# Splitting the biases on ScalarE and VectorE, and three smaller moves, in a post-norm transformer block

## Chip, cores and metric

One Trainium2 chip, eight NeuronCores, one launch. Each core computes 512 of the 4096 tokens (half of one batch row) on its own; the cores exchange nothing. The metric is the device time of the slowest core in microseconds. A profile is one execution of the whole program; its pages are those of the slowest core, and every other core can be asked for too.

## The reference

x has 4 batch rows of 1024 tokens with 256 features. Attention has 16 heads of 16 features. In blocks of 128 tokens a query sees its own block and block 0, and the queries of block 0 see all keys. Then a mixture of 64 routed experts (8 per token, hidden size 64) and 2 shared ones (hidden size 512):

```
qkv  = x @ w_qkv.T + b_qkv
attn = softmax(q*scale @ k.T + mask) @ v            # per head
x    = layernorm(x + attn @ w_out.T + b_out)
p    = softmax(x @ router_w + router_b); tw, ti = top_k(p, 8); tw /= sum(tw)
y    = sum_e  gate_e * (silu(x @ w1_e + b1_e) @ w2_e + b2_e)      # 64 experts
     + sum_s  (silu(x @ sw1_s + sb1_s) @ sw2_s + sb2_s)           # 2 shared
out  = layernorm(x + y)
```

## The kernel before

Everything is float32 in and out. Products run in float16 pairs: a scaled value is split into a high part (a cast by ScalarE) and a low part (the rest, by VectorE with one scalar-tensor-tensor instruction), and PE adds high*high, low*high and high*low. Each engine has one program in a fixed order, with semaphores between the engines; nothing is scheduled at run time.

**Start.** SP issues the loads (`INPUT_LOADS`, line 307): query and key weights of features 0 to 127, x of these features for all 1024 keys, the same two for features 128 to 255, and the value and output weights. ScalarE makes high parts in eight steps (`input_high`), VectorE low parts (`input_low`); steps 6 and 7 are the value and output weights. Behind the second load, and after VectorE has zeroed `braw`, SP loads two rows of biases (1344 columns: 768 of q, k and v, 256 of the output, 64 of the router, 256 of the shared experts). GpSimd splits them (`split_bias`, three instructions for each of two column ranges). PE computes six projections into six PSUM banks (`projection`, `bias_product`): keys twice and queries, for each half of the features. ScalarE and VectorE write their high and low parts (`qk_high`, `qk_low`; order keys, keys, queries, keys, keys, queries). Small splits of the router's weights and of b2 (`small_lows`) come ahead of `qk_low` on VectorE and ahead of `qk_high` on ScalarE. DMAs then stack the parts by quad of four heads (`stack_keys`, `stack_queries`; groups 0 and 1 are quad 0, group 2 quad 1, group 3 quads 2 and 3), from the queues of SP, GpSimd and ScalarE. ScalarE's share, the queries of group 2, stands in its program behind `values(0)`, its copy of the first four half-blocks of values out of PSUM. SP also loads the first two groups of expert weights (`graw`) between input loads and stacks. GpSimd, after its bias steps and its stack loads, splits expert weights for the first six of ten groups.

**Attention.** For each quad, PE computes twelve products for row maxima into a ring of three PSUM banks, two per step, and VectorE reduces each (`maximum`, line 642). Then the maxima are transposed (`rows`, line 990), VectorE turns them into rows (`max_rows`), and PE computes scores in six steps per quad (`scores`), with the maxima subtracted by a product. ScalarE takes the exponential (line 492), PE sums the values (`sum_values`, line 1046). A list (`VALUES_AFTER`) says behind how many maxima each of the sixteen half-value products is done; the first six entries are 0. A finished quad's sums are copied to `oacc` by ScalarE (line 500), transposed back (`output_back`, line 997), and normalised by VectorE (`normalize`). `BACK_STEP` and `FEATURE_STEP` place these in the sequence of the score steps: quad 0 at step 10, quad 1 at 16, quad 2 at 22, the features of quads 0 and 1 (`features`, `attention_halves`) at 18. Behind the last maxima the ring has only one bank, 7. The last quad follows by itself (line 1114).

**Output projection and first norm.** PE projects four tiles of 128 tokens, half of the features at a time. `last_features_low` makes the low part of the last features, in two halves of tokens; VectorE does `bn_stats`, ScalarE the square root.

**Experts.** 40 chunks of 128 hidden rows, 8 shared and 32 routed. A chunk is six 128x512 products up, silu on ScalarE, for routed chunks the gate on VectorE (line 756), high and low parts, and twelve 128x256 products down. The gate of a routed chunk is 128 rows of which each 64 are the same. For the first `PE_GATES` = 8 routed chunks, PE makes them by a product with a selector (`gate_rows_of`, line 1187). For the others, the gates go to memory (`gate_rows`) and come back spread over the partitions: one pair of DMAs of 512 KB each per four chunks, into four buffers (`spread`), lines 370 to 383.

## Time and profile before

| | us |
|---|---|
| timed runs shown | 196.74 and 212.72 (median 204.73) |
| the profiled execution | 194.96 |
| its span on the slowest core (4), first to last instruction | 193.2 |
| spans of the eight cores | 191.3 to 193.2 |
| PE busy | 173.5 (90%) |
| VectorE busy | 128.5 (67%) |
| ScalarE busy | 108.1 (56%) |
| GpSimd busy | 75.4 (39%) |

Times in the profile are counted from the first instruction of the span. "Busy" is time inside instructions; a matmul counts from start to its modelled end, so that a busy PE is not PE at its peak. The span is 1.8 us shorter than the time of the execution.

### The profile page before, as it was taken

To read this page: it belongs to the slowest core of one execution; us is meant where nothing else is said; L and a number is where in the kernel's file an instruction comes from. 1 tells how busy PE (TensorE), PEld (TensorE's weight loads), DVE (VectorE), ACT (ScalarE), POOL (GpSimd) and SP (SyncE) were. 2 spreads that over 40 slices of the span, in tenths; PEclk is the share of its full clock that TensorE was granted. 3 is DMA by queue.
4 is the path that set the end of the run, shared out by engine and by line. 5 is a ranking of instruction groups with operands and counts; after the bars stand their busy time and mean duration, and the time that the engine had idled before them with its cause. 6 is when DMAs were issued, how large, how long until landed. Compare 5 with 4: busy or idle time off the path is not lost.

```text
span 193.2 us, 4650 instructions; the slowest of 8 cores (191.3 to 193.2 us)
## 1 busy us (share of the span) xinstructions
PE 173.5 (90%) x1924; PEld 115.8 (60%) x1924; DVE 128.5 (67%) x251; ACT 108.1 (56%) x171; POOL 75.4 (39%) x100
## 2 busy tenths in 40 slices
PE   4799887886989898899999999999999999999990
PEld 1244664554555577676766666666656666666780
DVE  6499799895888316697354465897788444555473
ACT  3256331855575665599464566677676444444542
POOL 8197899999999999940000000000000000000000
PEclk9999999999999999999999999999999999999999
DMA  6897493055132232314013999926918000000003
GB/s 101 246 358 242 106 276 84 3 214 183 46 134 92 90 134 76 144 27 193 0 27 129 214 213 213 274 66 220 202 46 174 0 3 0 0 0 3 0 0 109
DMA packets 7916, 22.42 MB, mean 116 GB/s; under 512 B 1076, under 2 KB 1940, under 8 KB 6616
## 3 DMA queue, kind: packets, MB, share of 16 engines
q1 hardware_dynamic: 6552, 14.95, 30.5%
q0 software_dynamic: 1200, 6.98, 10.7%
q8 instruction: 15, 0.25, 0.5%
q10 hardware_dynamic: 144, 0.20, 0.5%
q14 instruction: 5, 0.04, 0.1%
HBM read 19.11 MB, written 0.66 MB: 102 GB/s over the span
## 4 chain that ended last, share of the span: by engine, by line
PE 70%; DVE 17%; DMA 5%; issue 4%; ACT 3%; DVEq 0%; SPq 0%; ACTq 0%
PE ps L875 55%; DVE mx L642 6%; PE ps L1046 4%; DMA xk<-x_keys 4%; DVE xl L609 3%; PE ps L978 2%; DVE wal L609 2%; DVE gx L642 1%; PE ps L1021 1%; PE ps L1033 1%; DMA qs<-xk 1%; PE ps L1187 1%; DVE rows L658 1%; PE ps L981 1%; ACT L519 1%
## 5 line engine op out<-in xcount | busy, mean ns | idle before, releaser
L875 PE MATMUL ps<-gh,probs 128*128 128x256 f16 x320 | 54.4, 273 | 0.0
L875 PE MATMUL ps<-xh,gh 128*128 128x512 f16 (+1 forms) x172 | 47.8, 364 | 0.7 <-ACT xh L504 0.7
L535 ACT ACTIVATE wa<-ps,bcol 128x512 f32<-128x512 f32 x40 | 27.3, 686 | 34.1 <-PE ps L875 34.1
L875 PE MATMUL ps<-gl,probs 128*128 128x256 f16 x160 | 43.6, 273 | 0.0
L875 PEld LDWEIGHTS ps<-gh,probs 128*128 128x128 f16 x320 | 31.3, 98 | 11.3
L492 ACT ACTIVATE probs<-ps 128x1024 f32<-128x1024 f32 (+1 forms) x24 | 22.4, 954 | 11.3 <-PE ps L1033 11.1
L433 POOL TENSOR_TENSOR gl<-graw,gh 128x512 f16<-128x512 f32 x24 | 27.0, 1149 | 0.0
L875 PE MATMUL ps<-xh,gl 128*128 128x512 f16 (+1 forms) x86 | 24.3, 364 | 0.0
L642 DVE TENSOR_REDUCE mx<-ps 128x2 f32<-128x512 f32 x32 | 20.4, 685 | 4.6 <-PE ps L978 4.2
L875 PEld LDWEIGHTS ps<-xh,gh 128*128 128x128 f16 x172 | 16.6, 98 | 11.2 <-ACT xh L504 1.2
L761 DVE TENSOR_TENSOR probs<-xk,probs 128x512 f16<-128x512 f32 x32 | 21.9, 684 | 0.1
L546 ACT ACTIVATE probs<-xk 128x512 f16<-128x512 f32 x32 | 19.9, 623 | 3.2 <-DVE xk L756 3.2
L875 PEld LDWEIGHTS ps<-gl,probs 128*128 128x128 f16 x160 | 15.7, 98 | 1.8
L425 POOL TENSOR_SCALAR graw<-graw 128x512 f32<-128x512 f32 x24 | 14.1, 615 | 0.4 <-DMA graw<-w_ffn 0.2
L1046 PE MATMUL ps<-probs,vs 128*17 128x64 f32 (+2 forms) x352 | 12.2, 274 | 2.1 <-issue 1.5
L428 POOL TENSOR_SCALAR gh<-graw 128x512 f16<-128x512 f32 x24 | 14.1, 609 | 0.0
L875 PEld LDWEIGHTS ps<-xh,gl 128*128 128x128 f16 x86 | 8.4, 98 | 8.8
L756 DVE TENSOR_TENSOR xk<-wa,ps 128x512 f32<-128x512 f32 x8 | 5.5, 688 | 11.9 <-PE ps L1187 11.9
L770 DVE SCALAR_TENSOR_TENSOR gl<-graw,gh 128x512 f16<-128x512 f32 x16 | 10.9, 683 | 0.0
L756 DVE TENSOR_TENSOR xk<-wa,last_spread 128x512 f32<-128x512 f32 x8 | 5.5, 692 | 8.1 <-ACT wa L535 8.1
L756 DVE TENSOR_TENSOR xk<-wa,ks 128x512 f32<-128x512 f32 x8 | 5.5, 690 | 7.5 <-ACT wa L535 7.5
L558 ACT ACTIVATE gh<-graw 128x512 f16<-128x512 f32 x16 | 9.9, 616 | 0.0
(159 smaller groups left out, 265.1 us busy)
## 6 DMA issues: line engine op xcount, KB each, us to landing
graw<-w_ffn POOLq DMA_DIRECT2D x6, 1024.0 KB, 6.0
graw<-w_ffn SPq DMA_DIRECT2D x4, 1024.0 KB, 9.2
qs<-gate_rows SPq DMA_DIRECT2D x4, 512.0 KB, 7.4
last_spread<-gate_rows SPq DMA_DIRECT2D x4, 512.0 KB, 9.1
ks<-gate_rows SPq DMA_DIRECT2D x4, 512.0 KB, 17.0
xk<-x_keys SPq DMA_DIRECT2D x2, 512.0 KB, 7.4
wa<-w_attn SPq DMA_DIRECT2D x2, 256.0 KB, 5.0
wa<-w_attn SPq DMA_DIRECT2D x1, 512.0 KB, 7.6
```

The lines of the kernel that those rows point to most:

```text
L425: pool.tensor_scalar(src[:, cols], src[:, cols], SW, 1.0, ALU.mult, ALU.mult).then_inc(s_split, 1)
L428: pool.tensor_scalar(high[:, cols], src[:, cols], 1.0, 1.0, ALU.mult, ALU.mult).then_inc(s_split, 1)
L433: pool.tensor_tensor(low[:, cols], src[:, cols], high[:, cols], ALU.subtract).then_inc(s_split, 1)
L492: act.activation(probs[unit % 2][:, 2 * c:2 * c + 2, 0:w], ps[:, score_bank(n, 0):score_bank(n, 0) + 2, 0:w], ACT.Exp, scale=HD**-0.5 / SQ ...
L535: act.activation(hs[c % 4], ps[:, c % U_BANKS, :], ACT.Silu, bias=bcol[:, c:c + 1], scale=1.0 / (SX * SW)).then_inc(s_silu, 1)
L546: act.activation(hh[c % 4], hc[c % 4], ACT.Copy).then_inc(s_hh, 1)
L642: dve.reduce_max(dst, src, axis=AX.X).then_inc(s_free, 1)
L756: dve.tensor_tensor(hc[c % 4], hs[c % 4], gates, ALU.mult).then_inc(s_hc, 1)
L761: dve.tensor_tensor(hl[c % 4], hc[c % 4], hh[c % 4], ALU.subtract).then_inc(s_hl, 1)
L770: dve.scalar_tensor_tensor(low, raw, SW, high, ALU.mult, ALU.subtract).then_inc(s_wlow, 1)
L875: last = pe.matmul(dst, s, m, start=start and n == 0, stop=stop and n == len(terms) - 1, skip_group_check=skip)
L1046: last = pe.matmul(ps[32 * g:32 * g + HD + 1, SUMS, dst:dst + w], vs[:, i, 4 * q + g, :], probs[unit % 2][:, g, src:src + w], start=u == 0 ...
```

## The change

- **Biases.** GpSimd's bias steps go. ScalarE makes the high parts with one copy, VectorE the low parts with one scalar-tensor-tensor on partitions 64 to 127, in two column ranges, 0 to 511 and 512 to 1343. The ranges are zeroed and loaded one by one. ScalarE does the first behind its first high step and the second behind all eight; VectorE does the first behind its first low step and the second behind three of the six `qk_low`, where the small splits now stand too.
- **x.** Its first half is loaded by ScalarE's queue, as ScalarE's first instruction.
- **Second group of expert weights.** SP loads it behind its stack DMAs; GpSimd's weight splits wait for VectorE's input, bias and small low parts.
- **Values.** Three half-value products stand ahead of the first maxima, and up to two follow each step.
- **Quads.** Quad 1 goes back at step 19, the features of quads 0 and 1 at 21. VectorE copies quad 2's sums, behind quad 1's normalisation; ScalarE copies the last quad's in two halves, and PE waits for each half.
- **First norm.** `last_features_low(1)` goes ahead of the statistics.
- **Gate rows.** PE makes the rows of the first 4 routed chunks, memory those of the other 28; the selector is half as wide.

```diff
-    PE_GATES = 8
+    PE_GATES = 4
...
-    VALUES_AFTER = [0, 0, 0, 0, 0, 0, 2, 4, 4, 6, 8, 8, 10, 12, 14, 16]
+    VALUES_AFTER = [0, 0, 0, 2, 2, 4, 4, 6, 6, 8, 8, 10, 10, 12, 14, 16]
...
-    BACK_STEP = {q: (q + 1) * STEPS + BACK_LAG for q in range(NQ - 1)}
+    BACK_STEP = {0: STEPS + BACK_LAG, 1: 3 * STEPS + 1, 2: 3 * STEPS + BACK_LAG}
...
+        BIAS_SPLITS = [slice(0, 2 * D), slice(2 * D, BW)]
...
         def _(sp):
+            def load_bias(n):
+                cols = BIAS_SPLITS[n]
+                sp.wait_ge(s_bzero, n + 1)
+                for j in range(2):
+                    sp.dma_start(braw[64 * j:64 * j + 2, cols], bias_rows[:, cols]).then_inc(s_blo[n], 16)
+
             for n, (is_weight, k, cols) in enumerate(INPUT_LOADS):
-                dst, src = (wa, w_attn) if is_weight else (xk, x_keys)
-                sp.dma_start(dst[:, k, cols], src[:, k, cols]).then_inc(s_in[n], 16)
-                if n == 1:
-                    sp.wait_ge(s_bzero, 1)
-                    for j in range(2):
-                        sp.dma_start(braw[64 * j:64 * j + 2, :], bias_rows).then_inc(s_blo, 16)
+                if n != 1:
+                    dst, src = (wa, w_attn) if is_weight else (xk, x_keys)
+                    sp.dma_start(dst[:, k, cols], src[:, k, cols]).then_inc(s_in[n], 16)
+                if n in (0, 2):
+                    load_bias(n // 2)
...
-            for g in range(2):
-                sp.dma_start(graw[g][:, :], w_ffn[g, :, :]).then_inc(s_early[g], 16)
+            sp.dma_start(graw[0][:, :], w_ffn[0, :, :]).then_inc(s_early[0], 16)
...
             stack_queries(sp, 3, s_stk[3])
+            sp.dma_start(graw[1][:, :], w_ffn[1, :, :]).then_inc(s_early[1], 16)
...
-            pool.wait_ge(s_blo, 2 * 16)
-            split_bias(slice(0, B_OUT), 0)
-            split_bias(slice(B_OUT, BW), 1)
...
+            pool.wait_ge(s_low, OUT_STEP + 1)
+            pool.wait_ge(s_blow, len(BIAS_SPLITS))
+            pool.wait_ge(s_sml, 2)
             for g in range(POOL_GROUPS):
                 split_group(g)
...
+            def bias_high(n):
+                act.wait_ge(s_blo[n], 2 * 16)
+                cols = BIAS_SPLITS[n]
+                act.activation(bpair[:, cols], braw[:, cols], ACT.Copy, scale=SW).then_inc(s_bhigh, 1)
+
+            act.dma_start(xk[:, 0, :], x_keys[:, 0, :]).then_inc(s_in[1], 16)
             for step in range(OUT_STEP + 1):
                 input_high(step)
+                if step == 0:
+                    bias_high(0)
+            bias_high(1)
...
-                done = q - 1 if s == 1 else q if n == NSTEPS - 1 else -1
-                if done >= 0:
+                done = q - 1 if s == 1 else -1
+                if 0 <= done < 2:
                     act.wait_ge(s_pv, (done + 1) * UNITS)
-                    if done >= 2:
-                        act.wait_ge(s_ring, ring_index("back", done - 2) + 1)
                     act.activation(oacc[done % 2], ps[:, SUMS, :], ACT.Copy).then_inc(s_oacc, 1)
+            act.wait_ge(s_pv, NQ * UNITS)
+            act.wait_ge(s_ring, ring_index("back", 1) + 1)
+            for h in range(2):
+                act.activation(oacc[1][:, HALF_TOKS[h]], ps[:, SUMS, HALF_TOKS[h]], ACT.Copy).then_inc(s_last_oacc, 1)
...
+            def bias_low(n):
+                cols = BIAS_SPLITS[n]
+                dve.wait_ge(s_bhigh, n + 1)
+                dve.scalar_tensor_tensor(bpair[HALF:128, cols], braw[HALF:128, cols], SW, bpair[HALF:128, cols],
+                                         ALU.mult, ALU.subtract).then_inc(s_blow, 1)
+
+            input_low(0)
+            bias_low(0)
+            for step in range(1, OUT_STEP + 1):
                 input_low(step)
+            for n in range(3):
+                qk_low(n)
+            bias_low(1)
             small_lows()
-            for n in range(6):
+            for n in range(3, 6):
                 qk_low(n)
...
                     normalize(q, r)
+                    if q == 1:
+                        dve.wait_ge(s_pv, (NQ - 1) * UNITS)
+                        dve.tensor_copy(oacc[0], ps[:, SUMS, :]).then_inc(s_oacc, 1)
...
             last_features_low(0)
+            last_features_low(1)
...
-                if h == 0:
-                    last_features_low(1)
...
-            pe.wait_ge(s_bstep, 3)
+            pe.wait_ge(s_blow, 1)
...
                 if j == 0:
                     pe.wait_ge(s_low, VALUE_STEP + 1)
+                    pe.wait_ge(s_blow, 2)
...
-            pe.wait_ge(s_oacc, NQ)
             for h in range(2):
+                pe.wait_ge(s_last_oacc, h + 1)
```

## Rows read from the trace of the kernel before

**Rows 1.** The page: busy tenths of GpSimd (part 2), chain of waits (part 4).
```profile
POOL 8197899999999999940000000000000000000000
...
PE 70%; DVE 17%; DMA 5%; issue 4%; ACT 3%; DVEq 0%; SPq 0%; ACTq 0%
```

**Rows 2.** Timeline of core 4, first 24 us: start, duration, engine, line, operation.
```profile
0.74 0.38 SPq L351 DMA_DIRECT2D wa<-w_attn  x1
...
1.18 0.42 SPq L351 DMA_DIRECT2D xk<-x_keys  x1
...
4.20 0.63 ACT L451 ACTIVATE wah<-wa 128x512 f16<-128x512 f32 x1 [2.18 <-DMA wa<-w_attn]
...
8.48 1.15 ACT L451 ACTIVATE xh<-xk 128x512 f16<-128x512 f32 x2 [3.65 <-DMA xk<-x_keys]
...
11.84 1.96 POOL L401 TENSOR_TENSOR bpair<-braw,bpair 64x768 f16<-64x768 f32 x1
...
13.41 1.15 ACT L451 ACTIVATE wah<-wa 128x512 f16<-128x512 f32 x2 [1.33 <-DMA wa<-w_attn]
...
15.33 2.83 DVE L609 SCALAR_TENSOR_TENSOR wal<-wa,wah 128x512 f16<-128x512 f32 x2
...
18.63 1.28 DVE L615 SCALAR_TENSOR_TENSOR kl<-ps,kh 128x512 f16<-128x512 f32 x2
...
23.41 2.48 DVE L642 TENSOR_REDUCE mx<-ps 128x2 f32<-128x512 f32 x4 [1.11 <-PE ps L978]
```

**Rows 3.** Timeline of core 0: ScalarE, the first reductions, the last transposes of maxima.
```profile
14.46 1.15 ACT L451 ACTIVATE wah<-wa 128x512 f16<-128x512 f32 x2 [0.98 <-DMA wa<-w_attn]
...
15.71 0.40 ACT L469 ACTIVATE b_high<-probs 128x256 f16<-128x256 f32 x1
16.02 1.06 ACT L457 ACTIVATE kh<-ps 128x512 f16<-128x512 f32 x2
...
22.78 2.48 DVE L642 TENSOR_REDUCE mx<-ps 128x2 f32<-128x512 f32 x4 [1.32 <-PE ps L978]
...
60.47 0.30 PE L990 MATMUL ps<-ident,gx 128*72 128x128 f32 x1
```

**Rows 4.** Timeline of core 2: the last attention weights, the first reductions.
```profile
15.03 1.15 ACT L451 ACTIVATE wah<-wa 128x512 f16<-128x512 f32 x2 [1.46 <-DMA wa<-w_attn]
...
23.56 2.48 DVE L642 TENSOR_REDUCE mx<-ps 128x2 f32<-128x512 f32 x4 [2.07 <-PE ps L978]
```

**Rows 5.** Timeline of PE on core 4: quad 1 back, last maxima, features.
```profile
59.63 0.66 PE L997 MATMUL ps<-ident,braw 128*128 128x128 f32 x4
...
61.01 0.30 PE L990 MATMUL ps<-ident,gx 128*72 128x128 f32 x1
...
63.03 0.63 PE L1006 MATMUL ps<-ident,kl 128*128 128x128 f32 x4 [0.50 <-DVE rows L658]
```

**Rows 6.** Timeline of core 4: quad 2's copy, ScalarE's table load, first statistics.
```profile
66.07 0.61 ACT L500 ACTIVATE braw<-ps 128x512 f32<-128x512 f32 x1
...
75.07 1.28 ACT L519 ACT_TABLE_LOAD   x1
...
75.28 0.76 DVE L717 BATCH_NORM_STATS2 bst<-ps 128x6 f32<-128x256 f32 x2 [0.60 <-PE ps L875]
```

**Rows 7.** DMA issues: queue, count, KB each, median us from issue to landing.
```profile
qs<-xk ACTq DMA_DIRECT2D x3, 64.0 KB, 3.7
...
qs<-xk POOLq DMA_DIRECT2D x3, 32.0 KB, 2.2
```

**Rows 8.** Core 4, experts: spread issue, gate-row product (chain of waits), fifth gate.
```profile
100.22 1.27 SPq L382 DMA_DIRECT2D qs<-gate_rows  x2
...
102.25 0.22 PE ps L1187
...
114.73 0.69 DVE L756 TENSOR_TENSOR xk<-wa,ps 128x512 f32<-128x512 f32 x1 [0.93 <-PE ps L1187]
```

**Rows 9.** Busy time by engine from 103 to 108 us, then clock, DMA share, GB/s.
```profile
103.00:108.00 5.00, 5.00 (x39) 3.51 (x37) 2.15 (x4) 2.47 (x4) 0.00 (x0) 1.00 0.74 204
```

More of the change, by code:

```diff
@@ L239, in post_ln_block_kernel @@
         s_bzero = sem("bias_rows_zeroed")
-        s_blo = sem("bias_rows_loaded")
+        s_blo = [sem(f"bias_rows_loaded{n}") for n in range(2)]
         s_in = [sem(f"inputs_loaded{n}") for n in range(5)]
@@ L247, in post_ln_block_kernel @@
         s_pool = sem("pool_setup_steps")
-        s_bstep = sem("bias_split_steps")
+        s_bhigh, s_blow = sem("bias_high"), sem("bias_low")
         s_split = sem("ffn_weight_split_steps")
@@ L266, in post_ln_block_kernel @@
         s_pv, s_oacc = sem("values_summed"), sem("quad_output_copied")
+        s_last_oacc = sem("last_quad_output_copied")
         s_rc = sem("reciprocal_sums_ready")
@@ L393, in load_group @@
                 pool.dma_start(graw[g % 2][:, :], w_ffn[g, :, :]).then_inc(s_raw[g % 2], 16)
-            def split_bias(cols, n):
-                pool.tensor_scalar(braw[:, cols], braw[:, cols], SW, 1.0, ALU.mult, ALU.mult).then_inc(s_bstep, 1)
-                pool.wait_ge(s_bstep, 3 * n + 1)
-                pool.tensor_scalar(bpair[:, cols], braw[:, cols], 1.0, 1.0, ALU.mult, ALU.mult).then_inc(s_bstep, 1)
-                pool.wait_ge(s_bstep, 3 * n + 2)
-                pool.tensor_tensor(bpair[64:128, cols], braw[64:128, cols], bpair[64:128, cols], ALU.subtract)\
-                    .then_inc(s_bstep, 1)
-                pool.wait_ge(s_bstep, 3 * n + 3)
             pool.memset(ksf, 0.0)\
@@ L591, in _ @@
         def _(dve):
-            dve.memset(braw[:, :], 0.0).then_inc(s_bzero, 1)
+            dve.memset(braw[:, BIAS_SPLITS[0]], 0.0).then_inc(s_bzero, 1)
             dve.memset(ones[:, :], SX).then_inc(s_init, 1)
+            dve.memset(braw[:, BIAS_SPLITS[1]], 0.0).then_inc(s_bzero, 1)
             dve.memset(ones_out[:, :], SC).then_inc(s_init, 1)
@@ L623, in small_lows @@
                     .then_inc(s_sml, 1)
-            for step in range(OUT_STEP + 1):
+            def bias_low(n):
[6 more added lines that the diff above has]
+            for step in range(1, OUT_STEP + 1):
                 input_low(step)
+            for n in range(3):
+                qk_low(n)
+            bias_low(1)
             small_lows()
-            for n in range(6):
+            for n in range(3, 6):
                 qk_low(n)
@@ L736, in build_pick @@
             def build_pick(n):
-                cols = slice(16 * n, 16 * n + 16)
+                width = 2 * PE_GATES
+                cols = slice(width * n, width * n + width)
                 dve.wait_ge(s_sel, 1)
-                dve.tensor_copy(pick[:, 1024 * n:1024 * n + 1024].rearrange("p (e m) -> p e m", m=HALF),
-                                sel[:, cols].unsqueeze(2).to_broadcast([128, 16, HALF])).then_inc(s_pick, 1)
+                dve.tensor_copy(pick[:, HALF * width * n:HALF * width * (n + 1)].rearrange("p (e m) -> p e m", m=HALF),
+                                sel[:, cols].unsqueeze(2).to_broadcast([128, width, HALF])).then_inc(s_pick, 1)
             dve.tensor_tensor(sel[:, :], ident[:, 0:2 * PE_GATES], ident[:, HALF:HALF + 2 * PE_GATES], ALU.add)\
@@ L1106, in _ @@
             pe.wait_ge(s_low, OUT_STEP + 1)
-            pe.wait_ge(s_bstep, 6)
             pe.wait_ge(s_isw, 1)
             begin_projection(0)
-            pe.wait_ge(s_oacc, NQ)
             for h in range(2):
+                pe.wait_ge(s_last_oacc, h + 1)
                 for j in range(2):
```

## Prediction

> **What bounds the kernel now.** I read the page's chain of waits first, since shares of busy time mix stages with different limits. It is 70% PE and 17% VectorE [rows 1]. Followed in order of time it falls into four stretches: up to 23.4 us loading, splitting and projecting; to 61 us a stream of row-maximum reductions on VectorE; to 79 us short steps that hand over between PE, ScalarE and VectorE; then expert products to 188 us, in which PE is busy without a gap [rows 9]. So an edit is worth something in the first stretch if it lets the reductions start earlier *on the core that ends last*, in the second and third if it stands in the chain, in the fourth if it takes columns off PE.
>
> Next, the timeline of the first stretch on the slowest core, 4 [rows 2]. ScalarE waits 3.65 us for the first half of x, issued at 1.18 us. Two 128x512 low parts of weights take VectorE 2.83 us there, while two of the same width further on, from PSUM, take 1.28: the difference goes with GpSimd, which splits the biases in the same time (its subtraction at 11.84 us is one of six steps). Reductions begin at 23.41.
>
> Then the other cores. The last attention weights (value and output columns) reach ScalarE at 13.41 on core 4, 14.46 on core 0, 15.03 on core 2 [rows 2 to 4]. Call that moment d. Reductions start at d+10.0, d+8.32 and d+8.53. Core 4 was therefore held by VectorE's slowed splits, cores 0 and 2 mainly by the weights' arrival and what follows it. From the first reduction to the last transposes of maxima it is 37.6 us on core 4 and 37.7 on core 0 [rows 2, 3, 5], so a start is worth the same at the end.
>
> **The change part by part.**
>
> *Start.* Removed: GpSimd's six bias steps, and with them the slowing of VectorE. Added: two copies on ScalarE and two subtractions on VectorE. The first of each (512 columns, 0.63 us as in row 4.20, and half of 1.28) lie in the wait for x and cost nothing; without that cover they would cost 0.6 us each. The second (832 columns) stand on the path, and no row has that width. ScalarE takes 0.40 for 256 columns [rows 3] and 0.63 for 512, so 832 lie between 0.63 and two of 512; the straight line gives 0.9, and 0.81 in a stream, where 512-column copies follow each other at 1.15 less 0.63. VectorE by the column from 0.64 would take 1.04; with a part that is fixed I take 0.95, bounds 0.64 and 1.28.
>
> On ScalarE the second copy is queued ahead of the key and query high parts. On core 0 these now start 1.56 us after d [rows 3], so they start at d+2.37, and the first ends at d+2.97. Three low parts follow on VectorE at 0.6 to 0.7 apiece, until d+4.9; then the bias subtraction to d+5.85, the small splits of the router's weights and b2 to d+6.4, and three more low parts to d+8.25. The stacks of the first quad, issued at d+4.9, need some 2.2 us to land [rows 7]; PE then fills the banks, ready at about d+7.8. VectorE is late next: reductions start at d+8.25. At unchanged d that is 1.75 us earlier on core 4, 0.28 on core 2 and 0.07 on core 0. The end is thus handed to core 0: its last transposes go from 60.47 to 60.40, against 61.01 on core 4 now. **Gain 0.61**, and not the 1.75 that core 4's rows alone suggest.
>
> Does d move? x's first half leaves at 0.74 instead of 1.18 [rows 2] and runs beside the first weights instead of behind them; the bytes to be moved ahead of the last weights stay the same. The nearest row for the benefit is that lead of 0.44 us; against it, x takes its share of the DMA engines from the weights. I take 0.4 earlier, and as bounds 2 earlier and 2.5 later (x's own wait of 3.65 us shows how far a first transfer can be off).
>
> *What now arrives just in time.* Three half-value products stand ahead of the first maxima, where six did, so ScalarE's copy of the first values moves behind the first maxima, and behind it quad 1's queries on ScalarE's DMA queue: about 2 us later against the first reduction. The last query low part ends at d+8.25, some 3 us before the second pair of heads needs it. Both have 0 to 1 us left after landings of 2.2 to 3.7 us [rows 7]; I charge 0.3, bounds 0 and 1.5. The other half-values cost nothing: two of them fit behind a step of maxima while VectorE reduces, as they do now. GpSimd's weight splits wait for VectorE's lows, and the load of the second weight group goes out behind all of SP's stacks, some 20 us later; GpSimd ends before half of the span [rows 1], and a finish up to 5 us later stays ahead of the chunks that read its groups, the sixth of them after 120 us. It would cost something only if it slipped by over 30 us.
>
> *Middle.* Quad 1's transposes (0.66) leave the step ahead of the last maxima, and its normalisation leaves VectorE there: the transposes of maxima move up by about 0.17. The transposes of features (0.63) leave the place between the last rows and the scores behind them [rows 5]. Both come back three steps later, where PE is nearly full, and there the second back-transposes must wait for both halves of the features on VectorE, since they share one bank. ScalarE is rid of the 0.61 copy of quad 2 [rows 6]; VectorE makes it in idle time, at about 0.7 (bounds 0.6 and 0.8), and PE's sum of the last quad waits for it, though not last. With the new order laid out step by step the last sum ends 0.33 earlier: **gain 0.33** (bounds 0 and 0.8; the whole 0.66 and 0.63 are not kept). The split last copy gains nothing: PE is busy with the first projection until both halves are there.
>
> *First layer norm.* The second low part of the features now stands ahead of the statistics, which start about 0.18 later. ScalarE's table load ends at 76.35, 0.1 behind the statistics of now [rows 6]; the later of the two counts: **loss 0.13** (bounds 0 and 0.3).
>
> *Gate rows.* Four products of 0.22 [rows 8] fall away where PE does not wait: **gain 0.87**. Instead chunks 4 to 7 read a spread. The spreads go out from 100.22, each transfer 512 KB; they begin to move at about 103 us, and at 204 GB/s [rows 9] the first two, which one group of four chunks needs, are through at about 108.5. VectorE asks for the fifth gate at 114.73 [rows 8]. Six us are left, so the added megabyte is hidden; beyond that each us costs one.
>
> **Sum.** 0.61 + 0.40 - 0.30 + 0.33 - 0.13 + 0.87 = 1.8 us. Against the profiled execution (194.96, of which 193.2 is the span): 193.2. The median shown, 204.73, is that of 196.74 and 212.72; the latter lies 8% above the others and I don't build on it. A timed run may stand up to 2 us higher, as 196.74 does.
>
> **Rivals.** (A) *The two queues really overlap* and the last weights land 1.6 us earlier or more on every core: 194.96 - (0.61 + 1.6 + 0.33 - 0.13 + 0.87) = 191.7. For: ScalarE idles while few bytes are asked for; against: the same engines serve both queues. (B) *Ending slower: the last weights land later*, because x and the tiny bias rows now share the engines with them. The place is ScalarE's wait ahead of the value columns; each us of d is one us at the end on core 0. The other terms hold 1.4 us, so from 1.4 later the kernel is slower; at 2.5 it is 196.1. (C) *The stacks come too late*: PE waits for quad 1's queries at that quad's first maxima, or for the second pair of heads, 1.5 us in sum: 194.4. (D) *Gate spreads land over 6 us late*, which takes a loading at less than half of the 204 GB/s; each us more costs one, 3 us give 196. (E) *The second queue moves nothing*, d stays: 194.96 - 1.4 = 193.6. For: the bytes are the same; against: the lead of 0.44.
>
> The Trainium skill (DMA: Bandwidth & Descriptors, "Issuing engines are not separate DMA queues") says that transfers started from several engines run on the same 16 DMA engines, and that starting them side by side saves only the time of issuing. That speaks for E. No run here yet shows the two queues side by side at the start.
>
> **How the numbers follow.** Forecast 0.40 (own range 191.9 to 194.4); E 0.22; A 0.14; C 0.11; B 0.10; D 0.03. The likeliest is 193.2. The range takes in A's centre with some more, and most of B: 191.0 to 195.9. Some 2% is what a measurement of this kernel can tell from no change, 3.9 us here. Faster by that needs A at its far end: 0.13. Slower by that needs B and D beyond their prices: 0.04. Within: 0.83.
>
> **What would show it.** Weight low parts of 0.6 to 0.7 on VectorE; key high parts 0.8 later after d; no idle time of VectorE ahead of the first reduction, at d+8.25; a last transposes row at 60 to 60.4 on the slowest core; transposes of features between scores at 65 to 66; four gate-row products, and no wait of VectorE for a spread. I am wrong if d moves by more than a us either way, if VectorE's second bias part takes over 1.3, or if PE waits for a stack at 28 to 31 us.

## The result and the profile after

The changed kernel takes 199.57 us (mean of 11 runs, 198.47 to 201.21), the kernel before 196.55 (mean of six, 195.12 to 197.84) in the same session. The ratio is **1.0154, 95% interval 1.0096 to 1.0211**: slower, by about 3 us, where 1.8 us of gain were forecast. The profiled execution takes 199.68 us, its slowest core 197.9. (In some executions one die runs disturbed; such runs, and core 2 of the last experiment's profile, are left out here and below, which leaves few runs of some kernels.)

The cores, first: microseconds from the first to the last instruction, and the mean granted clock of TensorE.

```profile
core 1: 192.7 us, clock 0.994
...
core 3: 197.9 us, clock 0.978
core 4: 197.2 us, clock 0.972
```

Cores 3 and 4 end together and for different reasons. I cut every core into the same four stretches, with d as in the prediction: d to the first reduction; the loop (first reduction to the end of the last one); from there to the first transposes of y; and from those to the end. The table is worked out from the timelines of all eight cores of each profiled execution (means; in brackets the cores' range).

| | d | d to first reduction | loop | to y | y to the end |
|---|---|---|---|---|---|
| before | 13.7 | 9.1 (8.3–10.1) | 36.8 (36.3–37.4) | 17.01 | 115.6 (115.3–115.9) |
| after | 14.5 | 9.4 (8.4–10.7) | 37.2 (35.8–40.0) | 17.48 | 117.3 (114.5–120.6) |
| after, core 3 | 15.6 | 9.0 | 36.0 | 17.27 | **120.0** |
| after, core 4 | 14.8 | 10.7 | **40.0** | 17.26 | 114.5 |

The largest loss lies where the forecast saw nothing but a gain, behind y. The place is VectorE's first low part of the expert stage. Core 3, VectorE: start, duration, line, operation, and in brackets the idle time before it.

```profile
81.77 0.69 DVE L754 SCALAR_TENSOR_TENSOR xh<-ps,xh 128x512 f16<-128x512 f32 x1 [0.96 <-ACT xh L511]
82.38 0.16 DVE L765 TENSOR_TENSOR kl<-ident 128x8 f32<-128x8 f32 x1
82.57 0.75 DVE L762 CAST probs<-kl 128x512 f16<-128x512 f32 x1
84.97 4.98 DVE L785 SCALAR_TENSOR_TENSOR probs<-wa,probs 128x512 f16<-128x512 f32 x1 [1.65 <-ACT probs L555]
...
91.12 1.29 DVE L785 SCALAR_TENSOR_TENSOR probs<-wa,probs 128x512 f16<-128x512 f32 x2
```

The same instruction takes 0.65 at 91.12, and 4.98 at 84.97. It isn't shown as waiting: the delay stands inside its duration. GpSimd on the same core, its waits for loads and its last group of weights:

```profile
25.70 2.36 POOL L418 TENSOR_SCALAR graw<-graw 128x512 f32<-128x512 f32 x4
...
38.67 2.36 POOL L418 TENSOR_SCALAR graw<-graw 128x512 f32<-128x512 f32 x4 [3.82 <-DMA graw<-w_ffn]
...
82.39 2.56 POOL L421 TENSOR_SCALAR gh<-graw 128x512 f16<-128x512 f32 x4
84.92 4.48 POOL L426 TENSOR_TENSOR gl<-graw,gh 128x512 f16<-128x512 f32 x4
89.70 0.60 POOL L400 DMA_DIRECT2D graw<-w_ffn  x1 [0.30 <-POOL gl L426]
```

GpSimd starts four subtractions at 84.92, 0.05 us ahead of VectorE's instruction, and ends them at 89.40; VectorE's ends at 89.95, that is 0.55 later, a little less than it takes alone. It was held until GpSimd had done all four. GpSimd was that late mainly because its second group's load, now issued behind all of SP's stacks, kept it waiting 3.82 us. PE's waits on core 3 and then on core 4 (what for, us in total, times, longest):

```profile
PE ps L897 <- issue: 3.8, 1, 3.8
PE ps L897 <- DVE probs L785: 3.8, 1, 3.8
```

```profile
PE ps L1001 <- DMA qs<-xk: 2.7, 1, 2.7
...
PE ps L897 <- issue: 1.8, 1, 1.8
```

The wait for L785 is 3.1 to 4.3 us on cores 0, 1, 3 and 5, 0.5 and 0.7 on 2 and 6, and nothing on 4 and 7. On these last four GpSimd has ended when the low part comes; the selector for the gate-row products, which VectorE builds ahead of it (L765), is held there instead, 0.50 to 3.48 us. The wait costs more than itself, as busy time by stretch on core 3 shows (from, to, length; busy PE, PE loads, VectorE, ScalarE, GpSimd; granted clock, DMA share, GB/s):

```profile
18.00:22.00 4.00, 0.37 (x5) 0.40 (x6) 3.35 (x6) 2.99 (x7) 1.83 (x4) 0.97 0.24 57
22.00:26.00 4.00, 4.00 (x42) 3.08 (x40) 3.28 (x6) 0.60 (x1) 3.16 (x7) 0.60 0.53 125
26.00:30.00 4.00, 4.00 (x62) 3.05 (x61) 3.73 (x7) 1.42 (x5) 4.00 (x8) 1.00 0.98 249
80.00:84.00 4.00, 3.97 (x38) 3.36 (x36) 2.32 (x5) 2.85 (x5) 3.97 (x8) 1.00 0.52 166
84.00:88.00 4.00, 2.26 (x36) 1.29 (x33) 3.02 (x1) 3.89 (x7) 4.00 (x5) 1.00 0.23 96
88.00:92.00 4.00, 1.99 (x10) 1.43 (x11) 3.93 (x6) 1.46 (x3) 2.01 (x3) 0.75 0.00 0
92.00:96.00 4.00, 4.00 (x24) 2.45 (x23) 3.42 (x19) 2.85 (x4) 0.00 (x0) 0.82 0.77 264
```

After PE's idle time the granted clock is 0.75 and 0.82 of full for 4 us each: PE spends part of them at the lower of its two levels (1.2 instead of 2.4 GHz), which is worth 0.25 x 4 + 0.18 x 4 = 1.7 us. With the wait of 3.8 that is 5.5; y to the end is 120.0 here against 114.5 on cores 4 and 7, which have no such wait.

Core 4 loses its time earlier instead. PE waits there for the second bias part (1.8 us, see below), then for a stack of queries ahead of the first maxima (2.7 us, until 24.77), and goes on at the lower level of its clock:

```profile
24.00:28.00 4.00, 3.23 (x28) 2.25 (x29) 1.72 (x3) 0.60 (x1) 3.97 (x8) 0.50 0.95 252
```

Its reductions start at d+10.7, and its loop is the longest of the eight.

The same idle time, with a lower clock behind it, shows in core 3's start. ScalarE, VectorE and PE there:

```profile
15.64 1.15 ACT L447 ACTIVATE wah<-wa 128x512 f16<-128x512 f32 x2 [3.30 <-DMA wa<-w_attn]
16.30 1.29 DVE L617 SCALAR_TENSOR_TENSOR wal<-wa,wah 128x512 f16<-128x512 f32 x2 [3.16 <-ACT wah L447]
16.69 0.88 ACT L464 ACTIVATE bpair<-braw 128x832 f16<-128x832 f32 x1
...
17.98 1.06 ACT L453 ACTIVATE kh<-ps 128x512 f16<-128x512 f32 x2
...
20.51 1.02 DVE L636 SCALAR_TENSOR_TENSOR bpair<-braw,bpair 64x832 f16<-64x832 f32 x1
...
21.63 0.29 PE L897 MATMUL ps<-wah,xh 128*128 128x128 f16 x2 [3.76 <-issue]
...
24.60 1.29 DVE L661 TENSOR_REDUCE mx<-ps 128x2 f32<-128x512 f32 x2 [0.62 <-PE ps L1001]
```

Against [rows 2 to 4]: the low parts of weights take 0.65 each instead of 1.41, as forecast, and the added bias parts 0.88 and 1.02. But PE stands idle from the last projection (17.87) until VectorE has ended the second bias part (21.53), which holds the values' columns; the half-values wait for that. PE's granted clock then is 0.60 at 22 to 26 us, and the first maxima come late: d+8.96 on this core.

The middle and the gates: the last transposes of maxima, 60.47 and 61.01 in [rows 3, 5], stand between 57.48 (core 0) and 65.49 (core 4). The fifth gate [rows 8] is read from memory at 119.38 without a wait (core 3). ScalarE's table load ends at 76.36 and the first statistics start at 75.44 on core 3, against 76.35 and 75.28 [rows 6].

### The profile page after: what moved, and what is told of

The parts are those of the page before. It is cut to its first block, busy times and chain, and to the rows that moved or that the text cites. A ratio compares the mean times of both kernels' runs of the same rounds, so it can differ in the third digit from the quotient of the medians.

```text
span 197.9 us, 4645 instructions; the slowest of 8 cores (192.7 to 197.9 us)
## 1 busy us (share of the span) xinstructions
PE 175.4 (89%) x1920; PEld 117.3 (59%) x1920; DVE 129.9 (66%) x255; ACT 108.4 (55%) x173; POOL 67.6 (34%) x94
## 4 chain that ended last, share of the span: by engine, by line
PE 76%; DVE 13%; issue 4%; ACT 3%; DMA 3%; DVEq 0%; SPq 0%; ACTq 0%
PE ps L897 56%; DVE mx L661 5%; PE ps L1069 4%; PE ps L906 4%; DMA braw<-bias_rows 3%; DVE probs L785 3%; PE ps L1001 2%; PE ps L1044 2%; DVE gx L661 1%; PE ps L1056 1%; PE ps L1004 1%; DVE rows L677 1%; PE ps L922 1%; PE ps L1020 1%; ACT xh L447 1%
## 5 line engine op out<-in xcount | busy, mean ns | idle before, releaser
L897 PE MATMUL ps<-gh,probs 128*128 128x256 f16 x320 | 55.5, 276 | 3.8 <-DVE probs L785 3.8
L897 PE MATMUL ps<-xh,gh 128*128 128x512 f16 (+1 forms) x172 | 48.3, 367 | 0.7 <-ACT xh L511 0.7
L897 PE MATMUL ps<-gl,probs 128*128 128x256 f16 x160 | 44.2, 276 | 0.0
L897 PEld LDWEIGHTS ps<-gh,probs 128*128 128x128 f16 x320 | 31.6, 99 | 15.6 <-DVE probs L785 4.2
L778 DVE TENSOR_TENSOR xk<-wa,ks 128x512 f32<-128x512 f32 x12 | 8.3, 691 | 8.5 <-ACT wa L542 8.5
L785 DVE SCALAR_TENSOR_TENSOR probs<-wa,probs 128x512 f16<-128x512 f32 x8 | 9.7, 1226 | 4.0 <-ACT probs L555 4.0
L778 DVE TENSOR_TENSOR xk<-wa,qs 128x512 f32<-128x512 f32 x8 | 5.5, 693 | 8.1 <-ACT wa L542 8.1
```

The costliest lines, as they stand in the source:

```text
L778: dve.tensor_tensor(hc[c % 4], hs[c % 4], gates, ALU.mult).then_inc(s_hc, 1)
L785: dve.scalar_tensor_tensor(hl[c % 4], hs[c % 4], SC, hh[c % 4], ALU.mult, ALU.subtract).then_inc(s_hl, 1)
L897: last = pe.matmul(dst, s, m, start=start and n == 0, stop=stop and n == len(terms) - 1, skip_group_check=skip)
```

## Experiments

What I set against each other: theory P, that VectorE is held off by GpSimd's late finish; theory S, that the loss is the later start and its lower clock. Beside the first four kernels stand only two runs of the kernel before, 194.68 and 194.69 us, so these four are given in us, without a ratio.

**1. The late load alone, in the kernel before**

```diff
-            for g in range(2):
-                sp.dma_start(graw[g][:, :], w_ffn[g, :, :]).then_inc(s_early[g], 16)
+            sp.dma_start(graw[0][:, :], w_ffn[0, :, :]).then_inc(s_early[0], 16)
...
             stack_queries(sp, 3, s_stk[3])
+            sp.dma_start(graw[1][:, :], w_ffn[1, :, :]).then_inc(s_early[1], 16)
```

> The kernel before with one edit: the load of the second group of FFN weights is issued by SyncE behind all of its stacks, as in the changed kernel. Theory P (VectorE held off by GpSimd): GpSimd then waits 3 to 4 us for that load and ends its weight splits at 86 to 88 us instead of 82 to 84; the first low part of the FFN stage (83 to 84.5 us) falls into the last of GpSimd's subtractions and takes 3 to 5 us instead of 0.69; TensorE waits 2 to 4 us for it. Time 2 to 3.5 us above the kernel before, a ratio of 1.010 to 1.018. Theory S (all of the loss is the later start and the lower granted clock there): nothing of the start changes here, so a ratio of 1.00, within 0.3%.

Measured: 198.54 to 199.94 us in four runs, 3.9 to 5.3 above the two of the kernel before. Core 4, VectorE:

```profile
80.14 0.25 DVE L743 TENSOR_TENSOR kl<-ident 128x16 f32<-128x16 f32 x1
80.42 1.07 DVE L740 CAST probs<-kl 128x1024 f16<-128x1024 f32 x1
82.74 5.40 DVE L763 SCALAR_TENSOR_TENSOR probs<-wa,probs 128x512 f16<-128x512 f32 x1 [1.24 <-ACT probs L548]
```

and GpSimd on that core:

```profile
80.29 2.84 POOL L428 TENSOR_SCALAR gh<-graw 128x512 f16<-128x512 f32 x4
83.11 4.48 POOL L433 TENSOR_TENSOR gl<-graw,gh 128x512 f16<-128x512 f32 x4
87.88 0.61 POOL L393 DMA_DIRECT2D graw<-w_ffn  x1 [0.30 <-POOL gl L433]
```

This single edit makes the whole stall: PE waits 1.6 to 4.2 us on all eight cores (on some the selector or its cast is held in place of the low part), and y to the end grows from 115.6 to 118.9 on the mean. GpSimd waits 1.4 to 4.4 us for its load and ends 2.5 later on the mean. On cores 0, 3 and 7, however, it ends at 83.6 to 83.9, which the latest cores before reach too, and PE still waits 2.2 to 2.5: there VectorE comes to the selector 1.0 to 2.9 us earlier. Theory S is out as the main cause. A side of the edit I had not seen: the loop is *shorter*, 35.7 instead of 36.8, as a megabyte less moves while the stacks do.

**2. The load early again, in the changed kernel**

```diff
-            sp.dma_start(graw[0][:, :], w_ffn[0, :, :]).then_inc(s_early[0], 16)
+            for g in range(2):
+                sp.dma_start(graw[g][:, :], w_ffn[g, :, :]).then_inc(s_early[g], 16)
...
-            sp.dma_start(graw[1][:, :], w_ffn[1, :, :]).then_inc(s_early[1], 16)
```

> The changed kernel with one edit undone: the second group's load goes back ahead of the stacks. Theory P: GpSimd's wait of 3 to 4 us for it is gone, its splits end at 83 to 86 us, the first low part of the FFN stage takes 0.7 us (up to 2 on the cores that are early), and TensorE's wait of up to 4.3 us for it falls below 1.5. Time 2 to 3.5 us below the changed kernel, that is a ratio to the kernel before of 0.998 to 1.006; what is left is the later start. Theory S: as the changed kernel, 1.012 to 1.018, as the cores that are last in the attention stay last.

Measured: 195.53 to 198.0 us, mean 197.1. The wait for the low part is gone on all eight cores, y to the end is 114.4 to 114.8. P holds for that stretch. The time does not come back to the kernel before: the loop is 37.9 on the mean, the start unmended.

**3. The values' bias in the first part**

```diff
-        BIAS_SPLITS = [slice(0, 2 * D), slice(2 * D, BW)]
+        BIAS_SPLITS = [slice(0, 3 * D), slice(3 * D, BW)]
...
-                    pe.wait_ge(s_blow, 2)
...
+            pe.wait_ge(s_blow, 2)
             begin_projection(0)
```

> The changed kernel with the bias cut at column 768 instead of 512, so that the values' columns are in the first part and the half-values no longer wait for VectorE's second bias part (that wait moves to the output projection). Theory S: TensorE's idle time ahead of the half-values (1.0 to 3.8 us) falls by 1.5 to 3, the granted clock stays at its upper level at 22 to 30 us, the first reductions come 8.2 to 8.4 us after the last weights reach ScalarE on every core (8.96 on core 3 before); worth 0.5 to 1 us of the time, a ratio to the kernel before of 1.010. Theory P: the cores come earlier to the FFN while GpSimd ends no earlier, so that what is gained at the start is waited for at the first low part: no change, 1.013 to 1.018.

Measured: 195.98 to 198.71 us in three runs. Busy time by stretch on core 3, to be read against the rows at 18 and 22 us above:

```profile
18.00:22.00 4.00, 3.12 (x36) 2.12 (x34) 3.74 (x7) 2.60 (x6) 2.21 (x5) 1.00 0.29 69
22.00:26.00 4.00, 2.79 (x40) 1.97 (x40) 3.63 (x7) 0.60 (x1) 3.44 (x7) 1.00 0.67 159
```

PE's idle time ahead of the half-values is gone, and on this core the granted clock stays at 1.00; on cores 0, 1 and 4 it still falls to 0.57 to 0.79, where five cores of the changed kernel had 0.50 to 0.60 at 22 to 26 us. Reductions start at d+8.2 to 8.4 on six cores (8.6 and 9.0 on the others): 0.9 us earlier on the mean than in the changed kernel. So S is a second, smaller cause. And P's bound is seen beside it: core 6 still spends 4.92 us in its low part. What PE meets in place of the bias is a stack, 1.8 to 3.4 us on seven cores.

**4. x's first half by SP's queue again**

```diff
-                if n != 1:
-                    dst, src = (wa, w_attn) if is_weight else (xk, x_keys)
-                    sp.dma_start(dst[:, k, cols], src[:, k, cols]).then_inc(s_in[n], 16)
+                dst, src = (wa, w_attn) if is_weight else (xk, x_keys)
+                sp.dma_start(dst[:, k, cols], src[:, k, cols]).then_inc(s_in[n], 16)
...
-            act.dma_start(xk[:, 0, :], x_keys[:, 0, :]).then_inc(s_in[1], 16)
```

> The changed kernel with one edit undone: the first half of x is issued by SyncE's queue again, not by ScalarE's. If the second queue is what makes the last attention weights reach ScalarE some 0.9 us later on the mean of the cores (12.7 to 15.6 against 12.2 to 15.0), they come back to 12.2 to 15.0, and the first reductions and GpSimd's start with them; time 0.5 to 1 us below the changed kernel, a ratio to the kernel before of 1.010. If that spread of cores is only the scatter of one execution, d lies anywhere in 12.2 to 15.6 and the time is that of the changed kernel, 1.013 to 1.018.

Measured: 199.12 and 199.21 us in two runs; d at 13.4 to 15.4, mean 14.6, as in the changed kernel (14.5). No effect of the queue on d is seen. The kernel of experiment 5 below, which loads as the kernel before does, has a mean d of 15.0, the kernel before 13.7: d scatters by a us between executions with the same start, so a few tenths could not be told.

**5. The later parts alone, and the gate rows alone, on the kernel before**

The first keeps the hunks of the gate rows, the second quad, the copies of the last two quads and the layer norm; the second is

```diff
-    PE_GATES = 8
+    PE_GATES = 4
```

with the selector half as wide.

> The kernel before with only the later parts of the change: four gate-row products, the earlier second quad, VectorE's copy of the third quad, the last quad in halves, the order at the first layer norm; nothing of the start, of GpSimd or of the loads is changed. What is on record expects 0.87 us from the gate rows and 0.20 from the rest, 1.07 below the kernel before, a ratio of 0.9945. What the traces so far show (4.5 us from a GpSimd wait apart): the first transposes of y to the end 114.5 us instead of 115.3 to 115.9, but the last maxima to y 17.26 us instead of 17.01, so 0.6 to 0.8 below the kernel before, 0.996 to 0.997.

> The kernel before with four gate-row products instead of eight, and a selector of half the width; nothing else. On record: 0.87 us, a ratio of 0.9955, all of it between the first transposes of y and the end (114.5 instead of 115.3 to 115.9 us on every core), none before. If the fifth gate waited for its spread, that stretch would be as long as before and VectorE would show a wait there. Beside the kernel with all of the later parts (0.997) it also tells what the middle is worth: on record 0.20 us of gain, by the traces so far nothing or a loss of 0.25 between the last maxima and y.

Measured: with all later parts 195.34 and 196.02 us in two runs, beside 194.84 to 197.70 of the kernel before (15 runs, mean 195.9), too few for a ratio; y to the end 114.5 to 114.9. Gate rows alone: ratio 0.9987 (0.9923 to 1.0052). y to the end is 114.5 on six cores, 0.9 to 1.4 us less than before, as forecast (0.87) or better. On cores 0 and 1 it is 117.5 and 117.1, with no wait to show for it. Core 0 by stretch:

```profile
84.00:88.00 4.00, 4.00 (x32) 2.90 (x31) 2.86 (x11) 3.92 (x6) 0.00 (x0) 1.00 0.69 260
...
92.00:96.00 4.00, 4.00 (x25) 2.65 (x24) 0.80 (x3) 1.45 (x3) 0.00 (x0) 0.81 0.00 0
...
100.00:104.00 4.00, 4.00 (x26) 2.56 (x24) 1.24 (x2) 1.69 (x3) 0.00 (x0) 0.81 0.74 202
```

PE is busy all along, and its granted clock is 0.81 from some 90 to 104 us on both; cores 2 and 3 of the same die have 1.00 there. What lowered it I can't tell from these runs. The middle: with the later parts the loop is 36.5 instead of 36.8, and the last reduction to y 17.26 instead of 17.01 on every core. ScalarE around the last quad, in the kernel with the later parts (core 4):

```profile
61.08 1.51 ACT L493 ACTIVATE probs<-ps 128x768 f32<-128x768 f32 x2 [0.70 <-PE ps L1039]
64.29 2.16 ACT L493 ACTIVATE probs<-ps 128x1024 f32<-128x1024 f32 x2 [1.70 <-PE ps L1039]
66.77 2.17 ACT L493 ACTIVATE probs<-ps 128x1024 f32<-128x1024 f32 x2 [0.32 <-PE ps L1039]
70.03 1.51 ACT L493 ACTIVATE probs<-ps 128x768 f32<-128x768 f32 x2 [1.10 <-PE ps L1039]
```

In [rows 6] ScalarE had a copy of 0.61 here. It is gone, and ScalarE waits 0.32 and 1.10 for PE's scores instead, where the kernel before had none and 0.44. The transposes of quad 1 and of the features that left PE earlier come back here; I take them for the reason, though no run undoes them alone. The middle shows no gain: the 0.25 less in the loop is below what the cores of one execution differ by (36.3 to 37.4 before), the 0.25 more behind it stands on every core.

**6. Both mends, with the new and the old order of the half-values**

The edits of experiments 2 and 3 together; the second kernel has besides

```diff
-    VALUES_AFTER = [0, 0, 0, 2, 2, 4, 4, 6, 6, 8, 8, 10, 10, 12, 14, 16]
+    VALUES_AFTER = [0, 0, 0, 0, 0, 0, 2, 4, 4, 6, 8, 8, 10, 12, 14, 16]
```

> The changed kernel with two mends: the second group's load ahead of the stacks, and the values' bias columns in the first bias part. If GpSimd's late finish and the wait for the second bias part are all that went wrong: first reductions 8.1 to 8.4 us after the last weights, the first low part of the FFN stage 0.69 us on every core, y to the end 114.5 us; 1.5 to 3.5 us below the changed kernel, a ratio to the kernel before of 0.992 to 1.003. If the stacks are a third cause (they arrive 2 to 3.4 us after TensorE is ready once nothing else is late), TensorE still waits 2 to 4 us for a stack, the time from the first to the last maxima is 37 to 39 us instead of 35.6, and the ratio is 1.003 to 1.010.

> The kernel with both mends and the old order of the half-values, six instead of three ahead of the first maxima. Each half-value is seven products of 128 columns, about 0.4 us at the full clock. If TensorE waits for stacks behind the third half-value anyway, the three more fill 1.2 us of that wait and shorten the loop: time up to 1 us below the kernel with three. If they only delay the first maxima of cores whose stacks are there, it is 0 to 0.5 us longer.

Measured: ratios to the kernel before 1.0012 (0.9971 to 1.0054) and 0.9981 (0.9938 to 1.0023), ten runs each. y to the end is 114.4 to 114.7 on all sixteen cores. The two mends remove the loss; the order of the half-values shows no difference. The start is not faster than that of the kernel before (d+9.0 and d+9.4 on the mean, before d+9.1). PE on core 3 of the kernel with both mends:

```profile
PE ps L1000 <- DMA qs<-xk: 4.7, 1, 4.7
```

On such a core the stacks end last. In this kernel the four cores on which PE waits 0.5 us or less for them start their reductions at d+8.4 to 8.6, the four on which it waits 1.6 to 4.7 at d+9.1 to 10.2. In experiment 3, with the second group's load behind the stacks, the mean was d+8.4: the megabyte ahead of the stacks costs the start some 0.6 us, about what the bias split was to gain (one execution of each kernel).

**7. Keys ahead of the last weights**

```diff
-            for step in range(OUT_STEP + 1):
+            for step in range(VALUE_STEP):
                 input_high(step)
...
+            for n in range(3):
+                qk_high(n)
+            input_high(VALUE_STEP)
+            for n in range(3, 6):
+                qk_high(n)
+            input_high(OUT_STEP)
             bias_high(1)
...
-            for n in range(6):
-                qk_high(n)
             values(0)
```

and VectorE's low parts in the same order, in the kernel with both mends.

> Both mends, and ScalarE and VectorE evict the first three projections ahead of the value weights and the last three ahead of the output weights, the second bias part and the small inputs, instead of behind all of them. If the start is bound by that order (key highs now start 2.35 us after the last weights, at 15 to 18 us, while the first projection is ready at 13 to 13.5): key highs at 13 to 14 us, first reductions at 20 to 21.5 us on every core instead of 21 to 25.8, GpSimd's start 2 to 3 us earlier with them, and the time 2 to 3 us below the kernel with both mends, a ratio of 0.980 to 0.990. If the stacks' transfers bound it instead, TensorE waits for them as much longer as the evictions are earlier and the time is that of the kernel with both mends.

Measured: ratio 1.0163 (1.0079 to 1.0248), slower, in three runs. The evictions are earlier (first key part at 14.90 on core 4, before the last weights), the first reductions are not: 22.1 to 25.4 us. PE waits 2.0 to 4.3 us for a stack on all eight cores, on core 4 the 4.3, with the DMA engines 0.92 and 0.91 busy, and the clock falls behind it:

```profile
22.00:26.00 4.00, 1.32 (x12) 0.94 (x13) 1.25 (x4) 0.00 (x0) 3.69 (x8) 0.84 0.92 249
26.00:30.00 4.00, 4.00 (x49) 2.91 (x46) 2.94 (x6) 1.93 (x6) 4.00 (x6) 0.73 0.91 223
```

So here the start is bound by the stacks' transfers, not by the evicting engines. Among the bytes that move at the time is the second group of expert weights: issued at 8.40, ahead of the stacks, it lands at 23.00 on this core. No run moves both groups behind them. My expectation named this as the rival, though not the lower clock and the longer loop (41.1 on this core) that follow.

**8. The load by GpSimd, behind its own stacks**

```diff
                 stack_keys(pool, group, s_key[group])
+            pool.dma_start(graw[1][:, :], w_ffn[1, :, :]).then_inc(s_early[1], 16)
```

in the kernel with four gate rows, and in the changed kernel with its start mended (the old order of the half-values with it), the middle and the first layer norm as before.

> The kernel before with four gate-row products, and with the second group's load issued by GpSimd itself, behind its own stacks and ahead of its splits, at 23 to 25 us: later than the first stacks, 5 us earlier than in the changed kernel. If a megabyte that moves ahead of the stacks is what stretches the loop of maxima (36.3 to 37.4 us with it, 35.6 without): the loop takes 35.6 to 36.3 us, GpSimd waits under 2 us for its load, and the time is 1 to 2 us below the kernel before, 0.990 to 0.995. If what is won there is lost again as GpSimd's later finish meets the first low part of the FFN stage that now comes earlier, y to the end is 115 to 116 us and the ratio that of the gate rows alone, 0.9955 or more.

> The changed kernel with the start mended (values' bias columns in the first part, the old order of the half-values, the second group's load issued by GpSimd behind its stacks) and the middle and the first layer norm as in the kernel before; the gate rows as changed. If the bias split on ScalarE and VectorE is worth what is on record once nothing works against it, the first reductions come 8.2 us after the last weights and the time is below that of the kernel with GpSimd's split and the same load, 0.986 to 0.992. If the later arrival of the last weights (14.3 us on the mean of the cores against 13.7) takes it back, the two are the same, 0.990 to 0.997.

Measured: 1.0024 (0.9979 to 1.0068) and 1.0061 (1.0017 to 1.0105): no different, and a little slower, where a gain was expected of the second. The loop is 35.6 to 35.9 on five and six cores, as hoped (one core of each takes about 40). GpSimd still waits up to 2.3 us for its load, and y to the end is 114.4 to 119.6. In the second, on core 7, the loop took 35.57, and then:

```profile
82.25 4.50 DVE L780 SCALAR_TENSOR_TENSOR probs<-wa,probs 128x512 f16<-128x512 f32 x1 [1.55 <-ACT probs L552]
```

```profile
81.72 4.48 POOL L424 TENSOR_TENSOR gl<-graw,gh 128x512 f16<-128x512 f32 x4
86.50 0.60 POOL L398 DMA_DIRECT2D graw<-w_ffn  x1 [0.30 <-POOL gl L424]
```

What is won ahead is given back at the same instruction: an earlier core meets GpSimd's subtractions where a later one finds them done.

**9. Eight of GpSimd's high parts on ScalarE, in the second kernel of 8**

```diff
+        HIGHS_AFTER = {3: ((1, 0),), 4: ((1, 1),), 9: ((2, 0), (2, 1)), 10: ((2, 2), (2, 3)), 15: ((3, 0), (3, 1))}
...
+                for g, piece in HIGHS_AFTER.get(n, ()):
+                    act.wait_ge(s_split, split_from[g] + piece + 1)
+                    cols = W_PIECES[piece]
+                    act.activation(gh[:, g, cols], graw[g % 2][:, cols], ACT.Copy).then_inc(s_act_split, 1)
```

> The kernel with the mended start and GpSimd's own load of the second group, and in it eight of GpSimd's high parts (two of group 1, four of group 2, two of group 3, 0.59 us each) made by ScalarE between its exponentials, so that GpSimd ends about 4 us earlier (its last load at 81 to 83 us instead of 85.5 to 87) with no load, stack or bias moved. If what the loop of maxima wins (35.6 us) is taken back only by VectorE being held until GpSimd ends, then no operation of VectorE's before the first low part takes over 2 us, TensorE's wait of 1.1 to 3.3 us for that low part is gone, y to the end is 114.5 us on every core, and the time is 2 to 4 us below that of the kernel with GpSimd's highs and 1 to 3 below the kernel before: 0.985 to 0.995. If the hold is not it, y to the end stays at 116 to 119 us and the ratio at 1.00 to 1.006. If ScalarE's eight copies (0.62 each) delay the exponentials, the loop grows from 35.6 by up to 1 us.

Measured: 0.997 (0.9908 to 1.0032), no different. GpSimd did *not* end earlier (its last load at 83.5 to 87.9 us), as it waited for ScalarE's parts:

```profile
51.56 4.51 POOL L433 TENSOR_TENSOR gl<-graw,gh 128x512 f16<-128x512 f32 x4 [2.96 <-ACT gh L517]
```

and the loop took 36.9 to 39.5. The cores were then late enough for the low part: no wait for it, y to the end 114.4 to 115.0. So this run does not tell what was expected of it, and no kernel here beats the kernel before by more than can be measured.

## Why the prediction was wrong

**The step that failed.** "GpSimd ends before half of the span [rows 1], and a finish up to 5 us later stays ahead of the chunks that read its groups ... It would cost something only if it slipped by over 30 us." So the sum had nothing for it. GpSimd did finish 5 us later (mean 87.8 against 82.7; with the load early again, in experiment 2, 84.2). The chunks that read its groups never waited for it; VectorE did, a neighbour that reads none of those weights there. Experiments 1, 2 and 6 show it from both sides: the late load alone makes the stall, and moving it back ends it. Price on a core that meets it: a wait of 3 to 4 us, and up to 1.9 more by the lower clock behind it.

I had used the mechanism myself, at the start, as low parts slowed beside GpSimd's bias steps. It is the same hold there: the pair that takes 2.83 us in [rows 2] ends at 18.16, 0.55 after GpSimd's subtraction on that core.

```profile
16.02 1.59 POOL L401 TENSOR_TENSOR bpair<-braw,bpair 64x576 f16<-64x576 f32 x1
```

And the trace of the kernel before showed it at the very place. Core 1 there, VectorE and then GpSimd:

```profile
79.58 0.69 DVE L733 SCALAR_TENSOR_TENSOR xh<-ps,xh 128x512 f16<-128x512 f32 x1 [0.96 <-ACT xh L504]
80.19 2.23 DVE L743 TENSOR_TENSOR kl<-ident 128x16 f32<-128x16 f32 x1
...
83.07 0.68 DVE L763 SCALAR_TENSOR_TENSOR probs<-wa,probs 128x512 f16<-128x512 f32 x1
```

```profile
77.90 4.49 POOL L433 TENSOR_TENSOR gl<-graw,gh 128x512 f16<-128x512 f32 x4
```

The selector, an operation of 16 columns, takes 2.23 us and ends with GpSimd's subtractions, at 82.42 against 82.39. It did so on all eight cores (0.89 to 2.23), and PE had no wait for the next low part on any. That low part starts 0.7 to 1.7 us behind GpSimd's last subtraction, and 0.7 is what the selector's end and the cast take. So the slack on VectorE could be read: a us or less, not 30.

The Trainium skill (SBUF — State Buffer, "Who interferes with whom") says that VectorE and GpSimd share one pair of ports, that an instruction of VectorE with two inputs in SBUF contends there with a GpSimd instruction that reads SBUF, and that the loser is blocked for the whole instruction. The traces agree: L743 and L785 (both inputs in SBUF) are held; L733 above, with one input from PSUM, takes its 0.69 amid the same subtractions. They go further in one thing: it is held not for one instruction of GpSimd (1.12 us) but through four in a row.

**Start, forecast 0.61 and 0.40.** The costs of the parts were right (0.65, 0.88, 1.02 us). Two things were missing. The half-values wait for the second bias part, so PE idles 1.0 to 3.8 us, and on five of the eight cores its clock falls (experiment 3 gives back 0.9 us of d to the first reduction); I had put that part on the keys' path and had not looked at who else waits for it. And the stacks, charged 0.3, hold the start back once the rest is out of the way: PE waits up to 4.7 us for them in experiment 6 and 2.0 to 4.3 on every core in experiment 7. With both mends the first reduction is as far behind d as before, and the gain is nothing. Of the "0.4 earlier" for d nothing is seen: its mean is 14.5 with ScalarE's queue and 14.6 with SP's (experiment 4), which fits rival E's mechanism, though d scatters by a us. The Trainium skill (DMA: Bandwidth & Descriptors, "Issuing engines are not separate DMA queues"), cited in the prediction, says that the queues end in the same 16 DMA engines; this pair agrees as far as the scatter lets one see.

**Middle and first layer norm, forecast 0.33 and -0.13.** The order of events was right, the end was not: no gain in sum (experiment 5), probably because PE's returned transposes are late next.

**Gate rows, forecast 0.87.** Right in its stretch: 0.9 to 1.4 us on six cores, without a wait for a spread. The time of the kernel with this part alone (0.9987, 0.9923 to 1.0052) does not tell it.

**The rivals.** C named the right resource at the wrong moment (28 to 31 us; it is the first maxima, at 20 to 25) and at too low a price (1.5 us, against waits of 1.7 to 2.7 on three cores of the changed kernel). B had the right sign by a cause that no run shows at work: that was luck. None had VectorE held by GpSimd.

## What to carry to other kernels

Before calling an engine's finish free, look at which instructions of its neighbour will run beside its last ones, and look for short instructions with long durations: a hold shows as duration, not as idle time. A transfer moved behind others has two prices, on who waits for its data and on whom that engine then collides with; in experiment 1 only the second cost time. Where several cores run the same program, cut all of them into the same stretches before naming a cause: here two cores ended together for two different ones.

## What I had not expected of the hardware

- One VectorE instruction held through four successive GpSimd subtractions: 4.92 to 5.62 us instead of 0.69, on six cores of four runs. A cast, with one input only, was held as well: 5.50 us instead of 0.69 on core 1 of experiment 1. Beside GpSimd's scaling instructions there is only some slowing, on both sides: on core 4 of experiment 1 a cast of 0.69 us takes 1.07, GpSimd's four take 2.84 instead of 2.35.
- A stall of PE of 3.8 us brought 1.7 more by the granted clock; one of 3.1 (core 1 of the changed kernel) brought none.
- A granted clock of 0.81 for some 14 us with PE busy throughout, on two of the four cores of a die (experiment 5, cores 0 and 1), its cause open.
